# A fused attention and gated-FFN block: the gate and up products of three token chunks formed as seven block products (Strassen-Winograd) instead of eight, and the setup matmuls moved one step later

## The edit

The rows of the hidden dimension (512) and the inner columns (2048) are each split into halves, and so are the tokens of a chunk (256 and 256). That makes gate and up each a product of 2x2 blocks, which Winograd's form of Strassen's scheme does with seven block products, four sums of weight blocks (S1 to S4, made once), four sums of input blocks (per chunk) and sums of the results. For each pair of inner tiles (j, 8 + j) the seven products are m1 to m7, each of eight matmuls of 256 columns (gate and up, two blocks of 128 rows, high and low part). The sums of three or more products are partly accumulated in PSUM; the rest is copied out by ScalarE (P1, U2, U3) and added by VectorE (C22, C11, C12). GpSimd forms the sums of weight blocks, S3 of the first two quarters in the last slots of the attention, the others during the down matmuls of chunk 0 and in the first pairs of chunk 1. The input sums of the next chunk are made by VectorE and split into high and low parts by ScalarE and VectorE during the down matmuls of the chunk before. The loops of chunks 1 to 3 are unrolled. In the setup, TensorE's "leftovers" 1 to 3 move from place 10 of a step to place 4 of the next; leftovers 0 stays. The scale of the FFN's input goes from 2048 to 512.

```diff
-X2_SCALE = 2048.0
+X2_SCALE = 512.0
+S3_AT = [FEED_AT + at for at in (15, 19, 23, 27)]
...
# GpSimd
+            def sum_s3(q, m):
+                left, a11, a12, a21, a22 = blocks(q)
...
+                pool.tensor_tensor(w_s3[m][:, :, left], a11[:, m, :, :], a21[:, m, :, :], ALU.subtract) ...
+            def sum_s1(q):
...
+                pool.tensor_tensor(a21, a21, a22, ALU.add).then_inc(w_s1_ready, 1)
+            def sum_s2(q):
...
+                pool.tensor_tensor(w_s2[:, :, :, left], a21, a11, ALU.subtract).then_inc(w_s2_ready, 1)
+            def sum_s4(q):
...
+                pool.tensor_tensor(w_s4[:, :, :, left], a12, w_s2[:, :, :, left], ALU.subtract).then_inc(w_s4_ready, 1)
...
+            sum_s1(0)
+            sum_s2(0)
+            sum_s4(0)
+            sum_s1(1)
             finish(0)
+            sum_s1(2)
+            sum_s2(2)
+            for c in range(FIRST, BATCH):
+                for j in range(PAIRS):
+                    low2(pair(c, j), j)
+                    low1(pair(c, j), j)
+                    if c == FIRST: ...   # one more sum of weight blocks after each of pairs 0 to 4
                 finish(c)
# ScalarE
+            for c in range(FIRST, BATCH):
+                operand_high(c)
+                for u in range(CTILES - 1):
+                    y_out(c - 1, u)
                 act.wait_ge(down_done, c * CTILES + 1)
+                for j in range(PAIRS + 1):
+                    n = pair(c, j)
+                    if j < PAIRS:
+                        copy_p1(n)
+                    if j:
+                        silu22(n - 1, PAIRS + j - 1)
+                        silu21(n - 1, PAIRS + j - 1)
+                    if j < PAIRS:
+                        copy_u2(n)
+                    if j == 0:
+                        y_out(c - 1, CTILES - 1)
+                    if j:
+                        high2(n - 1, j - 1)
+                        silu1(n - 1, j - 1)
+                    if j < PAIRS:
+                        copy_u3(n)
+                    if j:
+                        high1(n - 1, j - 1)
# VectorE
+            operand_sums(FIRST)
             finish(0)
-            with dve.Fori(1, BATCH) as c:
-                with dve.Fori(0, ITILES // 2) as j:
-                    for u in range(2):
-                        fuse(c * ITILES + (j * 2 + u), j * 2 + u, u)
+            for c in range(FIRST, BATCH):
+                for j in range(PAIRS):
+                    n = pair(c, j)
+                    add_c22(n)           # beta + U3, 512 elements
+                    fuse22(n, PAIRS + j) # 256 elements
+                    fuse21(n, PAIRS + j) # 256 elements
+                    add_c11(n)           # gamma + P1, 512 elements
+                    add_c12(n)           # beta + U2, 512 elements
+                    fuse1(n, j)          # 512 elements
+                if c + 1 < BATCH:
+                    operand_sums(c + 1)
                 finish(c)
# TensorE
-                projection(slot, [(3, 2, gram_values), (7, 1, since(1, xln_T)), (8, 3, scaled_T), (10, 6, keys), (10, 2, leftovers)])
+                projection(slot, [(3, 2, gram_values), (7, 1, since(1, xln_T)), (8, 3, scaled_T), (10, 6, keys), (10, 2, lambda t: leftovers(t) if t == 0 else None),
+                                  (4, 3, since(1, leftovers))])
...
-            with pe.Fori(1, BATCH) as c:
-                with pe.Fori(0, ITILES // 2) as j:
-                    for u in range(2):
-                        for m in range(2):
-                            hidden(m, c * ITILES + (j * 2 + u), j * 2 + u, u, c)
-                for u in range(CTILES):
-                    down(c, u)
+            for c in range(FIRST, BATCH):
+                def product(dst, w, xs, start, done):
+                    for m in range(2):
+                        for kk in range(2):
+                            for part in range(2):
+                                last = pe.matmul(dst[:, m, :].rearrange("p (s t) -> p s t", t=P), w(m, kk), xs(kk, part), ...)
+                    last.then_inc(done, 1)
...
+                def m1(j):
+                    wait(pe, w_fuse21, first + j - 1)
+                    product(alpha(j), weights(0, j), quarter(c, 0, 0), True, w_m1_done)
+                def m2(j):
+                    wait(pe, w_c11_ready, first + j)
+                    product(gamma, weights(2, j), quarter(c, 2, 0), True, w_m2_done)
+                def m3(j):
+                    summed(w_s4_ready, j)
+                    pe.wait_ge(w_c22_ready, first + j + 1)
+                    product(beta(j), weight_sum(w_s4, j), quarter(c, 2, 2), False, w_m3_done)
+                def m4(j):
+                    pe.wait_ge(w_u3_copied, first + j + 1)
+                    product(alpha(j), weights(2, PAIRS + j), quarter(c - 1, 2, 0), False, w_m4_done)
+                def m5(j):
+                    operands(j)
+                    summed(w_s1_ready, j)
+                    wait(pe, w_c12_ready, first + j - 1)
+                    product(beta(j), weights(0, PAIRS + j), quarter(c - 1, 0, 2), True, w_m5_done)
+                def m6(j):
+                    operands(j)
+                    summed(w_s2_ready, j)
+                    pe.wait_ge(w_p1_copied, first + j + 1)
+                    product(alpha(j), weight_sum(w_s2, j), quarter(c - 1, 0, 0), False, w_m6_done)
+                def m7(j):
+                    summed(w_s3_ready, j, 2)
+                    pe.wait_ge(w_u2_copied, first + j + 1)
+                    product(alpha(j), lambda m, kk: w_s3[m][:, kk, P * j:P * j + P], quarter(c - 1, 2, 2), False, w_m7_done)
...
+                m1(0)
+                m5(0)
+                m6(0)
+                m1(1)
+                m7(0)
+                for j in range(1, PAIRS):
+                    if j > 1:
+                        m1(j)
+                    m2(j - 1)
+                    m4(j - 1)
+                    m6(j)
+                    m3(j - 1)
+                    m5(j)
+                    m7(j)
+                m2(PAIRS - 1)
+                pe.wait_ge(y_read, c * CTILES + 1)
+                pe.wait_ge(w_lo1, first + 2)
+                down_pairs(0, (0,))
+                m4(PAIRS - 1)
+                down_pairs(0, (1,))
+                m3(PAIRS - 1)
+                pe.wait_ge(w_lo1, first + PAIRS - 1)
+                down_pairs(0, range(2, PAIRS - 1))
+                pe.wait_ge(w_lo1, first + PAIRS)
+                pe.wait_ge(w_lo2, first + PAIRS)
+                down_pairs(0, (PAIRS - 1,)).then_inc(down_done, 1)
+                for u in range(1, CTILES):
+                    pe.wait_ge(y_read, c * CTILES + (u + 1))
+                    down_pairs(u, range(PAIRS)).then_inc(down_done, 1)
```

More of the change, by code:

```diff
@@ L44 @@
 EARLY = 3
+PAIRS = ITILES // 2
+WCOLS = CHUNK // 2
+FIRST = 1
 SETUP_PE = ["mean", "vecT", "wuvT", "bdoT", "U", "G", "wukT", "bdqT", "N", "A", "fuseT",
@@ L167, in block_kernel @@
         Rc = sb("Rc", [P, SEQ // HD], f32)
-        T1 = sb("T1", [P, SEQ], f32)
-        RA = sb("RA", [P, SEQ], f32)
+        TR = sb("TR", [P, 2, SEQ], f32)
+        T1, RA = TR[:, 0, :], TR[:, 1, :]
         GMN = sb("GMN", [P, GROUPS, 3, P], f32)
@@ L240, in block_kernel @@
         f_out = WoT[:, :, :]
+        w_p1 = carve(STK, 0, [2, 2, WCOLS])
+        w_u2 = carve(STK, 2048, [2, 2, WCOLS])
+        w_u3 = bo_all[:, :].rearrange("p (m c) -> p m c", m=2)
+        w_e1 = TR[:, :, :]
+        x_sum = [carve(STK, at, [2, CTILES, P]) for at in (0, 2048)]
+        w_s2, w_s4 = (carve(REG_W, at, [2, 2, INTER // 2], f16) for at in (8192, 10240))
+        w_s3 = [carve(t, at, [2, INTER // 2], f16) for t, at in ((STK, 5120), (GMN, 0))]
         PS = ctx.enter_context(nc.psum_tensor("PS", [P, 8, 512], f32))
@@ L364, in block_kernel @@
         PRIMED = 2
+        w_s1_ready = sem("w_s1_ready")
+        w_s2_ready = sem("w_s2_ready")
+        w_s3_ready = sem("w_s3_ready")
+        w_s4_ready = sem("w_s4_ready")
+        w_sum_ready = sem("w_sum_ready")
+        w_op_ready = sem("w_op_ready")
+        w_ophi_ready = sem("w_ophi_ready")
+        w_oplo_ready = sem("w_oplo_ready")
+        w_m1_done = sem("w_m1_done")
+        w_m2_done = sem("w_m2_done")
+        w_m3_done = sem("w_m3_done")
+        w_m4_done = sem("w_m4_done")
+        w_m5_done = sem("w_m5_done")
+        w_m6_done = sem("w_m6_done")
+        w_m7_done = sem("w_m7_done")
+        w_p1_copied = sem("w_p1_copied")
+        w_u2_copied = sem("w_u2_copied")
+        w_u3_copied = sem("w_u3_copied")
+        w_c11_ready = sem("w_c11_ready")
+        w_c12_ready = sem("w_c12_ready")
+        w_c22_ready = sem("w_c22_ready")
+        w_silu1 = sem("w_silu1")
+        w_silu21 = sem("w_silu21")
+        w_silu22 = sem("w_silu22")
+        w_fuse1 = sem("w_fuse1")
+        w_fuse21 = sem("w_fuse21")
+        w_fuse22 = sem("w_fuse22")
+        w_hi1 = sem("w_hi1")
+        w_hi2 = sem("w_hi2")
+        w_lo1 = sem("w_lo1")
+        w_lo2 = sem("w_lo2")
```

(218 more changed lines are left out.)

13 lines of the change are left out of this document (added).

## The program it belongs to

```python
def reference(x, ...):                         # x: [4, 512, 512] f32
    x = x + _layernorm(_L0_attn_ref(_layernorm(x), ...))
    x = x + _layernorm(_L0_ffn_ref(_layernorm(x), w_gate, w_up, w_down, s_gate, s_up, s_down))
    return x

def _L0_ffn_ref(x, w_gate, w_up, w_down, s_gate, s_up, s_down):   # HIDDEN 512, INTER 2048, int8 weights
    gate = jax.nn.silu(_qmatmul(x, w_gate, s_gate))
    up = _qmatmul(x, w_up, s_up)
    return _qmatmul(gate * up, w_down, s_down)
```

## The kernel as it stood

| what | value |
|---|---|
| median of 3 runs | 701.92 us (701.8 to 704.37) |
| the profiled execution's own time | 704.12 us |
| its span | 702.4 us |
| mean granted TensorE clock | 0.982 |
| TensorE matmul (PE) busy | 656.6 us, 93% |
| TensorE weight load (PEld) busy | 332.5 us, 47% |
| VectorE (DVE) busy | 354.1 us, 50% |
| ScalarE (ACT) busy | 303.9 us, 43% |
| GpSimd (POOL) busy | 319.5 us, 45% |

### Its profile

How to read it: one execution, slowest core, us unless ns; L and a number is a source line. 1 busy time by engine, 2 the same in 40 slices (tenths; PEclk the granted TensorE clock), 3 DMA queues, 4 the chain that set the end, 5 groups by cost and what they waited for, 6 DMA issues and landing times.

```text
span 702.4 us, 12393 instructions
## 1 busy us (share of the span) xinstructions
PE 656.6 (93%) x4042; PEld 332.5 (47%) x4042; DVE 354.1 (50%) x748; ACT 303.9 (43%) x480; POOL 319.5 (45%) x436
## 2 busy tenths in 40 slices
PE   7677989998999999899999999999999999999995
PEld 6565445555544444434444444444444444444442
DVE  4775767776677888856564552322223221322222
ACT  3444556666565655555445341233213331043310
POOL 5664657776764455564354451233222332233321
PEclk9998999999999999999999999999999999999998
DMA  9434443233233332443033000100000000000001
GB/s 218 106 96 115 109 105 108 83 103 89 77 79 94 90 91 78 121 152 91 18 89 89 16 1 15 46 0 0 0 31 30 0 0 0 30 30 0 0 15 45
DMA packets 55627, 43.20 MB, mean 62 GB/s; under 512 B 31200, under 2 KB 45600, under 8 KB 55584
## 3 DMA queue, kind: packets, MB, share of 16 engines
q1 hardware_dynamic: 51072, 36.19, 19.0%
q0 software_dynamic: 3232, 6.29, 3.2%
q10 hardware_dynamic: 1280, 0.16, 0.2%
HBM read 26.77 MB, written 12.71 MB: 56 GB/s over the span
## 4 chain that ended last, share of the span: by engine, by line
PE 82%; DVE 9%; ACT 3%; issue 3%; DMA 2%; POOL 1%; SPq 0%; ACTq 0%; DVEq 0%; POOLq 0%
PE PS L1301 31%; PE PS L1327 16%; PE PS L1268 10%; PE PS L1280 7%; PE PS L1140 4%; PE PS L1223 4%; DVE rowmax L934 3%; PE PS L1241 2%; PE PS L1225 1%; PE PS L1107 1%; DVE REG_W L861 1%; ACT REG_P L676 1%; PE PS L1244 1%; PE PS L1292 1%; DMA REG_P<-in_L_attn_Wuv 1%
## 5 line engine op out<-in xcount | busy, mean ns | idle before, releaser
L1301 PE MATMUL PS<-OT,REG_W 128*128 (+1 forms) x1024 | 225.7, 379 | 0.0
L1301 PEld LDWEIGHTS PS<-OT,REG_W 128*128 (+1 forms) x1024 | 99.8, 98 | 124.4 <-issue 9.5
L676 ACT ACTIVATE REG_P<-PS,kscale 128x512 f32<-128x512 f32 x160 | 107.0, 689 | 88.6 <-PE PS L1241 52.7
L934 DVE TENSOR_REDUCE rowmax<-PS 128x1 f32<-128x512 f32 (+3 forms) x176 | 108.6, 631 | 65.1 <-PE PS L1225 64.9
L563 POOL TENSOR_TENSOR REG_P<-STK,REG_P 128x512 f32 (+1 forms) x64 | 73.9, 1156 | 123.9 <-ACT REG_P L707 123.9
L1038 DVE SCALAR_TENSOR_TENSOR STK<-PS,sup,STK 128x512 f32<-128x512 f32 x64 | 48.0, 751 | 117.2 <-PE PS L1301 111.9
L519 POOL TENSOR_SCALAR_AFFINE_SELECT REG_P<-REG_P 128x256 f32<-128x256 f32 (+1 forms) x160 | 59.4, 376 | 74.4 <-ACT REG_P L676 73.7
L707 ACT ACTIVATE REG_P<-STK 128x512 f32 (+1 forms) x64 | 40.1, 627 | 93.0 <-DVE STK L1038 93.0
L1223 PE MATMUL PS<-STK 96*128 96x512 f16 (+3 forms) x256 | 64.5, 303 | 6.4 <-DVE rowmax L934 4.4
L1280 PE MATMUL PS<-WoT,OT 128*128 128x512 f32 x128 | 64.8, 600 | 1.0 <-DVE REG_W L877 0.6
L1327 PE MATMUL PS<-STK,REG_P 128*128 128x512 f16 x256 | 57.9, 379 | 0.0
(11 more groups left out here) (154 smaller groups left out, 848.4 us busy)
## 6 DMA issues: line engine op xcount, KB each, us to landing
REG_W<-in_L_attn_x SPq DMA_DIRECT2D x32, 256.0 KB, 2.9
STK<-SX SPq DMA_DIRECT2D x48, 128.0 KB, 3.1
STK<-SK SPq DMA_DIRECT2D x48, 128.0 KB, 3.4
SX<-REG_W SPq DMA_DIRECT2D x16, 256.0 KB, 3.2
SK<-REG_W SPq DMA_DIRECT2D x16, 256.0 KB, 2.4
out_x<-WoT SPq DMA_DIRECT2D x16, 256.0 KB, 2.0
REG_W<-in_L_ffn_w_gate POOLq DMA_DIRECT2D x4, 512.0 KB, 3.6
REG_W<-in_L_ffn_w_up POOLq DMA_DIRECT2D x4, 512.0 KB, 3.7
```

The source lines that it names most:

```text
L676: act.activation(prob[:, n % 2, k, :], bank(2 + v % 2), ACT.Exp, scale=kscale[:, 2:3])\
L934: dve.tensor_reduce(rowmax[:, n % 2, heads[0]:heads[-1] + 1, s], PS[:, u % 2, 0:len(heads) * w].rearrange("p (i c) -> p i c", c=w), AX.X, ...
L1301: last = pe.matmul(bank(2 * m + u).rearrange("p (s t) -> p s t", t=P), w_gu[:, m, k, bass.ds(i * P, P)], x2T[:, bass.ds(c * GROUPS + k, 1) ...
```

## A guess before measuring

The prediction took TensorE alone to set the pace of chunks 1 to 3. From 701.9 us it took 20.7 for matmuls, added 4 for the ring and 3 for chunk edges, and took 3 for setup: 685.2, predicted as 685, range 678 to 694.

## Timing with the edit

Faster: a run takes 3.2% less time than it did.

| what | before | after |
|---|---|---|
| median of the runs | 702.54 us (701.8 to 704.37, 4 runs) | 679.8 us (679.41 to 683.5, 4 runs) |
| span of the profiled execution | 702.4 us | 677.8 us |
| mean granted TensorE clock | 0.982 | 0.993 |
| PE / PEld busy | 656.6 / 332.5 us | 635.9 / 383.3 us |
| DVE / ACT / POOL busy | 354.1 / 303.9 / 319.5 us | 440.8 / 353.7 / 361.6 us |

The ratio after to before is 0.9678, with a 95% interval of 0.9652 to 0.9705: about 22.7 us faster.

The account below looks back on a forecast made before the run.

Parts of the forecast that it names:

- the matmuls: TensorE's gate and up work, chunks 1 to 3: seven products take 6.04 us for 6.91 a pair; 24 pairs save 20.7 us.
- the ring: Per pair on ScalarE and VectorE, copy P1 through high part: 6.0 to 7.0 us, taken as 6.2; 24 pairs lose about 4.
- the setup: Later setup products remove most of TensorE's waits of 2.1 and 1.7 us; 3 us of that reach the end.
- the fourth term: Chunk edges: a loss of 1 us each, 3 us in all.
- the bounds given: The ring's three 256-element steps cost between half and all of their 512-element rows, 1.05 to 2.1 us.
- The strongest way to slower: 256-element steps cost as much as 512-element ones; a 7.0 us ring takes back 23 us: 707 us; slower overall 0.04.
- The edges of the chunks: Each loses 1 us, 3 us in all, above all the last pair's steps behind 4.3 us of down matmuls.
- GpSimd's sums of weights stay hidden: GpSimd's forming of the weight block sums was claimed to stay hidden; no time was added for it.

## Review

### Why the prediction was right, and where its steps missed

The time came out at 679.8 us, where 685 was predicted, with a range of 678 to 694. The direction and the main mechanism were right: TensorE alone sets the pace of chunks 1 to 3, and an eighth of its gate and up work there is gone. Three terms were mis-sized: the matmuls were to save 20.7 us and save 18.7, the ring was to cost 4 us and costs nothing in chunks 2 and 3, the setup was to give 3 us and gives about 6.5. The first partly offsets the other two, and that is luck; so is the fourth term, which had nearly the right size for another reason.

- **Main cause: TensorE streams seven eighths of the gate and up columns where it alone sets the pace.** With the block products alone, the setup as before, the kernel took 686.3 us beside 703.1, a ratio of 0.978 or 15.5 us of the 22.7. In the two traces chunks 1 to 3 took 82.9 us each before, and 79.5, 77.0 and 76.8 after. The prediction gave the matmuls 20.7 us. It had read 0.109 us for a 256-column matmul from a lone pair of them, but then used half of the 512-column matmul's 0.216 us. The 56 matmuls of a pair ran at 0.1094 us each, 6.13 us instead of 6.04, so 24 pairs save 24 x (6.91 - 6.13) = 18.7 us. A matmul of half the width costs a little more than half. The Trainium skill's page "TensorE: Matmul & The Clock Gate", section "Back-to-back issue gap", gives N / 2.4 + 2.5 ns for a matmul of N columns alone at the full clock, which is an estimate of 109.2 ns for 256 columns and 215.8 ns for 512; the trace agrees with both, here in a stream with a new weight load for each matmul.
- **The ring on ScalarE and VectorE was priced too long: this step failed.** It was predicted at 6.2 us for a pair (6.0 to 7.0), a little over TensorE's pace, costing 4 us. In chunks 2 and 3 it costs nothing: TensorE never waits for it. With TensorE's work in the block products halved, the period of a pair in chunk 2 fell from 6.12 to 5.37 us and the kernel to 667.1 us: the ring is 5.4 us long and had 0.7 us of slack in each pair there. In chunk 1 of that run, where GpSimd's sums pushed its other work beside VectorE's, a turn took 5.8 to 6.0 us, so the slack was nearly used up. The sum had added full durations and 0.12 us for every hop. In the trace the copy out of PSUM took 0.58 us and not 0.67, the additions 0.68 and not 0.75, the silu 0.72, a little more than the 0.67 of the sum; operations in a row on one engine start before the one ahead ends (the high part took 0.63 us, the next copy started 0.54 us after it); and the hops took 0.03 to 0.09 us. The short operations cost 0.48 to 0.50 us, about two thirds of the long ones, well inside the bounds given. The Trainium skill's page "ScalarE: Activation LUTs", section "What ACT_TABLE_LOAD costs", says that activations in a row overlap by about 93 ns; the 0.63 us against 0.54 here agree.
- **The strongest way to slower, a ring of 7.0 us and 707 us, did not happen**, for the same reason: it needed operations of 256 elements as dear as those of 512 and a full hop at each step.
- **The edges of the chunks were put at 3 us, and they took 3.3**: three chunks of 8 x 6.13 + 27.63 = 76.67 us would be 230.0 us, and they took 233.3. But the reason was another. The end of a chunk, where the last pair's silu, multiply, high and low part stand behind 4.3 us of down matmuls, cost 0.1 to 0.4 us in chunks 2 and 3. Most was the start of chunk 1: **"GpSimd's sums of weights stay hidden" was wrong.** With those sums cut to one column a block, chunk 1 took 77.3 us instead of 79.5. They stood in GpSimd's order ahead of its small layernorm operations of chunk 0, these ahead of ScalarE's normalization, and that ahead of the first copy that TensorE waited for. They also slowed VectorE's additions beside them; the share of each was not separated.
- **The setup was put at 3 us and gave 6 to 8.** With the setup products moved alone the kernel took 695.4 us beside 703.1 (0.991 by ratio, 6.3 us; 7.7 by the medians); putting them back in the changed kernel cost 6.5 us. The prediction had read two waits of TensorE, 2.1 and 1.7 us, and counted most of them. There was a third, 2.0 us, on a line that was not looked at. All three lay on the chain of waits of the kernel before, all 5.8 us but 0.5 vanished, and the gain lasted to the end of the kernel.

With the measured terms the sum is 701.9 - 18.7 + 0 + 3.3 - 6.5 = 680.0 us, against 679.8. The last term is itself the distance from the kernel with the block products alone, so the check is the sum without it: 686.5 us, against the 686.3 that this kernel took.

What stays open is the last 2 us of the early lead. The profiled execution of the changed kernel was 8.9 us ahead at the start of chunk 1, but executions with the same setup differ by 2 to 3 us there, and the granted clock of the first 80 us differs between them as well. Which of the two moves the other was not tried.

### What to carry to other kernels

To know whether a chain of helpers can keep up with a faster TensorE, find the ring: the steps from one turn's operation to the same one a turn later. Add start-to-start distances, not durations, and take off the waits on TensorE. To measure it, halve TensorE's work and read the period that is left; here that turned a guess of 6.0 to 7.0 us into 5.37. When work is added to an engine that is half idle, its share of busy time says nothing about the cost: look at what small operation stands behind it in that engine's order, and put the long ones behind, not ahead of, those that others wait for (such an order was not tried here).

### What the runs showed of the hardware

VectorE and GpSimd slow each other when GpSimd reads SBUF and both inputs of VectorE's operation lie there. VectorE's sums of the first input operands (L1265, two operations of 1024 elements) and its additions of the residual (L1288, 512 elements, both inputs in SBUF) from the down matmuls of chunk 0 into the first pairs of chunk 1, with GpSimd's sums of weights at full size (groups by line and shape: busy us, mean ns of one, idle before):

```profile
L1265 DVE TENSOR_TENSOR STK<-OT 128x1024 f32<-128x1024 f16 x2 | 6.1, 3098 | 3.3 <-POOL REG_P L621 3.3
L1288 DVE TENSOR_TENSOR WoT<-STK,V 128x512 f32<-128x512 f32 x4 | 5.5, 1366 | 8.1 <-ACT STK L889 8.1
L1333 DVE TENSOR_TENSOR TR<-PS,STK 128x512 f32<-128x512 f32 x2 | 1.4, 675 | 0.0
```

and in the run with those sums cut to one column a block:

```profile
L1265 DVE TENSOR_TENSOR STK<-OT 128x1024 f32<-128x1024 f16 x2 | 2.4, 1224 | 3.3 <-POOL REG_P L621 3.3
L1288 DVE TENSOR_TENSOR WoT<-STK,V 128x512 f32<-128x512 f32 x4 | 2.7, 676 | 4.4 <-ACT STK L889 4.4
L1333 DVE TENSOR_TENSOR TR<-PS,STK 128x512 f32<-128x512 f32 x2 | 1.4, 682 | 0.0
```

The same operations took 3.10 us instead of 1.22 and 1.37 instead of 0.68, while the one with an input from PSUM stayed at 0.68. The second of its two ran beside a sum of GpSimd: it took 0.68 us at 452.27, the sum S4 of the third quarter ran from 451.63 to 453.94. GpSimd was slowed too: its sum at 414.77, beside L1265, took 2.92 us, where the shortest sums of that size took 2.12. The Trainium skill's page "SBUF — State Buffer", section "Who interferes with whom", states it so: a VectorE instruction with two SBUF inputs contends with a GpSimd instruction that reads SBUF, one with at most one SBUF input and outside the two-port modes does not. Both traces agree. I had priced GpSimd's added work as if it ran beside VectorE's without touching it. It was not free: a slowed addition of 1.75 us, at 442.57, stands at the start of the chain of one of TensorE's waits in chunk 1. No run here separates what the slowing cost by itself.
